# Two routed mixtures in a six-phase decoder kernel: where the rows of a job return to token order

### What does this kernel compute?

```python
# layer 0: shared expert and routed experts of width 176
scores = softmax(x @ W_router); topk_vals, topk_idx = top_k(scores, 2)
h = silu(einsum('td,edh->eth', xf, We_gate)) * einsum('td,edh->eth', xf, We_up)
y_all = einsum('eth,ehd->etd', h, We_down)
out = einsum('etd,te->td', y_all, combine) + shared
# layer 1: no shared expert, width 256, biases, clamped gate
top_vals, top_idx = top_k(h @ router_weight.T + router_bias, 2); top_w = softmax(top_vals)
gate_up = einsum('th,ehj->etj', h, gate_up_proj) + gate_up_proj_bias
act = (clip(up, -7, 7) + 1) * (min(gate, 7) * sigmoid(1.702 * gate))
out = einsum('te,eth->th', scores, einsum('eti,eih->eth', act, down_proj) + down_proj_bias)
```

### What was edited?

Four things, in both mixtures.

- Each row carries a 257th number, the row of `rows_out` it goes to: the token for a first pick, the token plus 4096 for a second, and a row of a part that nobody reads for cleared rows. `xn`, `zero`, `xg` and `rows_in` have 257 columns. GpSimd scatters the first picks of a group, and after the next group's first picks it waits for them, adds 4096 to the column and scatters the second picks. The spare part of `rows_in` grows from 128 to 1024 rows.
- In the job loop the result is no longer stored by SyncE. GpSimd copies the 257th column of a loaded job to a list of integers (`place`) and scatters the result tile to these rows (`take`).
- The last stage has no gathers: SyncE loads 16 times four tiles from `rows_out`, which stands in token order, into 8 slots.
- On TensorE and VectorE the reads of the table stand before the waits of their step; TensorE's for the down matmul stands before the turning matmuls. `shift`, `moved` and the old `homes` are gone.

```diff
@@ SyncE
-                sp.dma_start(rows_in[SPARE:SPARE + P, :], zero[:, :]).then_inc(sems["spare_ready"], 16)
+                sp.dma_start(rows_in[SPARE:SPARE + E * P, :].rearrange("(e p) d -> p e d", p=P), zero[:, E:2 * E, :]).then_inc(sems["spare_ready"], 16)
...
                 def bring(job):
                     wait_past(sp, sems["turned"], job, 4)
+                    wait_past(sp, sems["placed"], job, 4)
...
-                def take(job):
-                    sp.wait_ge(sems["y_ready"], job.n + 1)
-                    sp.dma_start(tiles_out[job.n, :, :], ye[job.i][:, :]).then_inc(sems[f"row_out{job.i}"], 16)
...
                 run_jobs(sp, sync_step)
+                for i in range(2):
+                    sp.wait_ge(sems[f"row_out{i}"], 16 * (NJ // 2))
+                for c in range(GROUPS):
+                    for s in range(PICKS):
+                        n = c * PICKS + s
+                        if n >= SLOTS:
+                            sp.wait_ge(sems["added"], (n - SLOTS + 1) * TPG)
+                        at_row = s * TOKENS + c * TG
+                        sp.dma_start(back[:, n % SLOTS * TPG:(n % SLOTS + 1) * TPG, 0:D],
+                                     rows_out[at_row:at_row + TG, :].rearrange("(t p) d -> p t d", p=P)).then_inc(sems[f"back{n % SLOTS}"], 16)
@@ GpSimd
-                step(nc.gpsimd.memset(zero[:, :], 0.0))
+                step(nc.gpsimd.memset(zero[:, :, 0:D], 0.0))
+                step(nc.gpsimd.iota(token_i[:, 0:TILES], [[P, TILES]], base=0, channel_multiplier=1))
+                step(nc.gpsimd.iota(token_i[:, TILES:TILES + 2 * E], [[P, 2 * E]], base=NOBODY, channel_multiplier=1))
+                step(nc.gpsimd.tensor_copy(xn[:, :, D], token_i[:, 0:TILES]))
+                step(nc.gpsimd.tensor_copy(zero[:, :, D], token_i[:, TILES:TILES + 2 * E]))
...
+                def second_picks(g):
+                    ts = slice(g * TPG, (g + 1) * TPG)
+                    pool.wait_ge(sems[f"first_scattered{g % 2}"], 16 * TPG * (g // 2 + 1))
+                    nc.gpsimd.tensor_scalar(xn[:, ts, D], xn[:, ts, D], float(TOKENS), None, ALU.add).then_inc(sems["second_pick"], 1)
+                    pool.wait_ge(sems["second_pick"], g + 1)
+                    scatter(g, 1, sems["scattered"])
...
                 for g in range(GROUPS):
                     pool.wait_ge(sems["spots_ready"], g + 1)
-                    (8 scatters of group g)
+                    scatter(g, 0, sems[f"first_scattered{g % 2}"])
                     if g + 2 < GROUPS:
                         scale(g + 2)
+                    if g > 0:
+                        second_picks(g - 1)
+                second_picks(GROUPS - 1)
-                (64 gathers into back)
+                def place(n):
+                    pool.wait_ge(sems[f"row_in{n % 4}"], n // 4 * 16 + 16)
+                    if n >= 4:
+                        pool.wait_ge(sems[f"row_out{n % 2}"], (n // 2 - 1) * 16)
+                    nc.gpsimd.tensor_copy(homes[n % 4][:, :], xg[n % 4][:, D:ROW]).then_inc(sems["placed"], 1)
+                def take(n):
+                    pool.wait_ge(sems["placed"], n + 1)
+                    pool.wait_ge(sems["y_ready"], n + 1)
+                    nc.gpsimd.indirect_dma_start(out=rows_out, out_offset=bass.IndirectOffsetOnAxis(ap=homes[n % 4][:, 0:1], axis=0),
+                                                 in_=ye[n % 2][:, :], in_offset=None).then_inc(sems[f"row_out{n % 2}"], 16)
+                for n in range(NJ + 2):
+                    if n < NJ:
+                        place(n)
+                    if n >= 2:
+                        take(n - 2)
@@ VectorE
                 def gate(job):
+                    if clamped:
+                        off = dve.value_load(table[0:1, 1, bass.ds(job.n, 1)], min_val=0, max_val=(E - 1) * F2)
                     dve.wait_ge(sems["gu_ps"], job.n + 1)
                     wait_past(dve, sems["h_ps"], job, 2)
-                        off = dve.value_load(table[0:1, 1, bass.ds(job.n, 1)], min_val=0, max_val=(E - 1) * F2)
...
@@ TensorE
                 def tensor_step(coming, turning, here, turning_h, leaving):
                     if here:
-                        gate_up(here)
+                        gate_up(here, gate_up_place(here))
+                    leave_at = down_place(leaving) if leaving else None
                     if turning:
                         turn(turning)
                     if turning_h:
                         turn_h(turning_h)
                     if leaving:
-                        down(leaving)
+                        down(leaving, leave_at)
```

More of the change, by code:

```diff
@@ L1430 @@
 SPARE = ROWS
+ROW = D + 1
+NOBODY = PICKS * TOKENS
 ALPHA, LIMIT = 1.702, 7.0
@@ L1501, in mixture @@
         held = mem.sbuf(f"{tag}_held", [P, PICKS, TPG, E])
-        shift, moved = mem.sbuf(f"{tag}_shift", [P, E]), mem.sbuf(f"{tag}_moved", [P, PICKS, TILES])
         at = mem.sbuf(f"{tag}_at", [P, TPG, E])
         spot = mem.sbuf(f"{tag}_spot", [P, PICKS, TILES])
-        spots, homes = mem.sbuf(f"{tag}_spots", [P, PICKS, TILES], I32), mem.sbuf(f"{tag}_homes", [P, PICKS, TILES], I32)
+        spots = mem.sbuf(f"{tag}_spots", [P, PICKS, TILES], I32)
+        homes = [mem.sbuf(f"{tag}_homes{i}", [P, 1], I32) for i in range(4)]
         weight = mem.sbuf(f"{tag}_weight", [P, PICKS, TILES])
@@ L1516, in two @@
             return [mem.sbuf(f"{tag}_{name}{i}", shape) for i in range(2)]
-        xg, xgT = [mem.sbuf(f"{tag}_xg{i}", [P, D]) for i in range(4)], two("xgT", [P, KT, P])
+        xg, xgT = [mem.sbuf(f"{tag}_xg{i}", [P, ROW]) for i in range(4)], two("xgT", [P, KT, P])
         gu = two("gu", [P, F2]) if clamped else None
@@ L1607, in scale, with scatter @@
                     nc.gpsimd.tensor_tensor(rstd[:, ts], mv[:, ts, 1], half[:, :], ALU.pow).then_inc(sems["rstd_ready"], 1)
+                def scatter(g, s, landed):
+                    for t in range(g * TPG, (g + 1) * TPG):
+                        nc.gpsimd.indirect_dma_start(out=rows_in, out_offset=bass.IndirectOffsetOnAxis(ap=spots[:, s, t:t + 1], axis=0),
+                                                     in_=xn[:, t, :], in_offset=None).then_inc(landed, 16)
+                def second_picks(g):
[4 more added lines that the diff above has]
+                    scatter(g, 1, sems["scattered"])
                 step.settle()
@@ L1778, in _ @@
                 step(nc.vector.tensor_tensor(idle[:, :], count[:, :], upto[:, E - 1:E].to_broadcast([P, NJ]), ALU.is_ge))
-                step(nc.vector.tensor_scalar(source[:, :], first[:, :], -1.0, float(SPARE), ALU.mult, ALU.add))
+                step(nc.vector.scalar_tensor_tensor(source[:, :], count[:, :], float(P), first[:, :], ALU.mult, ALU.subtract))
+                step.settle()
+                step(nc.vector.tensor_scalar(source[:, :], source[:, :], float(SPARE - (NJ - E) * P), None, ALU.add))
                 step.settle()
@@ L1815, in leave @@
                     i = job.i
+                    if clamped:
+                        off = dve.value_load(table[0:1, 2, bass.ds(job.n, 1)], min_val=0, max_val=(E - 1) * D)
                     dve.wait_ge(sems["y_ps"], job.n + 1)
@@ L1829, in vector_step @@
                         leave(leaving)
[L1831 to L1836, removed]
                 run_jobs(dve, vector_step)
-                for t in range(TILES):
+                for c in range(GROUPS):
                     for s in range(PICKS):
-                        n = t * PICKS + s
+                        n = c * PICKS + s
                         dve.wait_ge(sems[f"back{n % SLOTS}"], 16 * (n // SLOTS + 1))
-                        if s > 0:
-                            dve.wait_ge(sems["added"], n)
-                        nc.vector.scalar_tensor_tensor(x_sb[:, t, :], back[:, n % SLOTS, :], weight[:, s, t:t + 1], x_sb[:, t, :], ALU.mult, ALU.add).then_inc(sems["added"], 1)
+                        for j in range(TPG):
+                            t = c * TPG + j
+                            if s > 0:
+                                dve.wait_ge(sems["added"], (n - 1) * TPG + j + 1)
+                            nc.vector.scalar_tensor_tensor(x_sb[:, t, :], back[:, n % SLOTS * TPG + j, 0:D], weight[:, s, t:t + 1], x_sb[:, t, :],
+                                                           ALU.mult, ALU.add).then_inc(sems["added"], 1)
             @block.scalar
@@ L1992, in turn_h, with down @@
                     last.then_inc(sems["h_ps"], 1)
-                def down(job):
+                def down(job, off):
                     i = job.i
```

54 lines of the change are left out of this document (18 added, 36 removed).

### What does the profiler show before the change?

How to read it: one execution, slowest core, us unless ns; L and a number is a source line. 1 busy time by engine, 2 the same in 40 slices (tenths; PEclk the granted TensorE clock), 3 DMA queues, 4 the chain that set the end, 5 groups by cost and what they waited for, 6 DMA issues and landing times. The chain is left out here.

```text
span 6964.3 us, 201035 instructions
## 1 busy us (share of the span) xinstructions
PE 5747.8 (83%) x68832; PEld 4031.1 (58%) x68833; DVE 5091.3 (73%) x11259; ACT 3753.1 (54%) x7483; POOL 3102.7 (45%) x5159
## 2 busy tenths in 40 slices
PE   5878999879377888888888888888888888688584
PEld 4757888645135555555555555655555555577342
DVE  6966777652357888888888888888888888655564
ACT  2324444302146767666666767676666767477121
POOL 2320000130336666666666666666666666400403
PEclk9989999889689999999999999999999999899697
DMA  1000000112300000000000000000000000001213
GB/s 34 0 17 6 5 5 5 43 49 81 86 18 15 13 16 16 13 16 13 16 13 16 13 16 15 14 16 13 16 13 16 13 16 14 10 13 35 100 63 102
DMA packets 137622, 172.75 MB, mean 25 GB/s; under 512 B 29104, under 2 KB 112144, under 8 KB 136720
## 3 DMA queue, kind: packets, MB, share of 16 engines
q1 hardware_dynamic: 125200, 137.43, 6.4%
q0 software_dynamic: 12288, 33.57, 1.5%
HBM read 128.74 MB, written 42.21 MB: 25 GB/s over the span
## 5 line engine op out<-in xcount | busy, mean ns | idle before, releaser
L2519 DVE TENSOR_TENSOR d_kq<-d_qkv,d_pre 128x512 f32<-128x512 f32 x768 | 567.0, 738 | 207.8 <-ACT d_pre L2743 207.8
L2484 DVE SCALAR_TENSOR_TENSOR d_y<-d_ps_kv,d_head,d_y 128x504 f32<-128x504 f32 (+2 forms) x768 | 561.8, 732 | 53.0 <-ACT d_y L2697 34.6
L2857 PE MATMUL d_ps_kv<-d_xnT,d_wqkv 128*128 (+1 forms) x1024 | 545.9, 659 | 38.4 <-issue 16.6
L1589 POOL MEMSET m_earlier<- 128x64 f32 x2 | 0.3, 152 | 1262.9 <-POOLq L3084 1262.9
L2945 PE MATMUL d_ps_tx<-d_T,d_W 64*64 64x64 f32 x10240 | 447.8, 228 | 107.1 <-ACT d_T L2689 107.1
L2945 PEld LDWEIGHTS d_ps_tx<-d_T,d_W 64*64 64x64 f32 x10240 | 365.9, 138 | 189.1 <-issue 160.1
L2935 PEld LDWEIGHTS d_ps_tx<-d_W,d_NT 64*64 64x64 f32 x10240 | 349.6, 134 | 208.5 <-issue 206.2
L2345 POOL TENSOR_TENSOR d_roots<-d_radicand,d_power 128x20 f32<-128x20 f32 x128 | 459.3, 3588 | 10.0
L2922 PE MATMUL d_ps_level<-d_kq,d_ks 128*64 128x64 f32 x10240 | 441.4, 229 | 0.7 <-ACT d_vT L2660 0.7
L2935 PE MATMUL d_ps_tx<-d_W,d_NT 64*64 64x64 f32 x10240 | 437.8, 225 | 2.7 <-DVE d_W L2566 2.7
L2689 ACT COPY d_T<-d_ps_tx 128x128 f32<-128x128 f32 x640 | 169.8, 265 | 458.3 <-PE d_ps_tx L2935 455.3
(11 more groups left out here) (461 smaller groups left out, 16669.7 us busy)
## 6 DMA issues: line engine op xcount, KB each, us to landing
d_wqkv<-in_d_wqkv SPq DMA_DIRECT2D x128, 384.0 KB, 3.1
m_xg<-m_rows_in SPq DMA_DIRECT2D x144, 128.0 KB, 2.0
m_rows_out<-m_ye SPq DMA_DIRECT2D x144, 128.0 KB, 1.7
b_ctx<-in_ctx SPq DMA_DIRECT2D x64, 128.0 KB, 2.0
d_wg<-in_d_wg SPq DMA_DIRECT2D x128, 64.0 KB, 2.6
x_sb<-in_x SPq DMA_DIRECT2D x8, 512.0 KB, 7.5
m_wgu<-in_m_wgu SPq DMA_DIRECT2D x2, 2048.0 KB
out<-x_sb SPq DMA_DIRECT2D x8, 512.0 KB, 3.5
```

The source lines that it names most:

```text
L2484: ins = nc.vector.scalar_tensor_tensor(out3, in3, head[A.i][:, tap:tap + 1], out3, ALU.mult, ALU.add)
L2519: nc.vector.tensor_tensor(dst, src, by, ALU.mult).then_inc(sems["kq_ready"], 1)
L2857: last = nc.tensor.matmul(ps_qkv[j], wqkv[u.i][:, j, kt, :], xnT[:, kt, tokens(u)], start=(kt == 0), stop=(kt == KT - 1))
```

### What were the times without the change?

| what | us |
|---|---|
| median of 3 runs | 6961.89 (6960.28 to 6986.48) |
| span of the profiled execution, first to last instruction | 6964.3 |
| PE busy | 5747.8 (83%) |
| DVE busy | 5091.3 (73%) |
| ACT busy | 3753.1 (54%) |
| POOL busy | 3102.7 (45%) |

### Faster or slower?

Change in run time: -1.4%.

The changed kernel takes 6872.4 us (median of 4 runs, 6866.6 to 6876.7) beside 6965.2 for the kernel before: a ratio of 0.986, 95% interval 0.985 to 0.988. The forecast was 6872. The profiled span fell from 6964.3 to 6870.7, by 93.6, where my sum was 89.5. That agreement is partly luck: the two largest misses, 16.8 us in the last stages and 15.5 in the job loop of the second mixture, point in opposite directions.

What follows compares the result with a forecast made beforehand. Bounds: GpSimd's gathers in the last stages, a TensorE-ScalarE ring in the first loop, VectorE's stream in the second. -86.8 - 9 - 2 - 2 + 3 + 1 + 6.3 = -89.5 from 6961.9 gave 6872; range 6850 to 6902.

Steps and rivals of the forecast that it cites:

- Last stage, -86.8 forecast: End of both mixtures: plain loads replace 64 gathers each, VectorE's adds then decide; 43.4 us less, twice.
- 0.535: Last stage: us per VectorE add, from two adds taking 1.07 together; 64 adds last 34.2 us.
- Cost nothing, with 17 us of cover: Last stage: eight output stores queue behind load 15 on SyncE, yet the last store still follows the last add.
- Job loop of the first mixture, -9: Table read ahead of the wait brings the ring to TensorE's floor: 64 x (3.015 - 2.87), from -9 to 0.
- The first jobs, -2 in all: First mixture's first four jobs, with cold matmuls, save 0.5 us each by the moved reads.
- Job loop of the second mixture, -2: VectorE-bound loop: -6 from steps with open waits, +4 for the scatter beside VectorE.
- just misses: Second loop: scatter ends 1.68 us after line 1821 starts, line 1803 starts at 1.73; collision priced at 0.05 a job.
- Its rival: The port, 10%: scatter starts 0.1 to 0.3 us later, line 1803 waits; 0.2 each gives 6886, 0.96 gives 6937.
- The -6 for open waits: Second loop: moved reads help only steps with an open wait, 68 x (4.13 - 4.04).
- Moved within a stream stays in it: Second loop: VectorE is bound by its own stream, so moving table reads gains only where waits were open.
- Head, +3.0 and +1: Before normalisation: GpSimd's larger clear delays constants 4.1 us; +3.0 in the second mixture, +1 in the first.
- Routing, +6.3: End of the second routing: 12 scatters queue instead of 8, so first rows load 6.3 us later; hidden in the first.

Runs made afterwards that it cites:

- e3: The changed kernel, but each add of the last stage waits for the add just before it; 6889.6 us, 0.988 of the kernel before.
- e4: The changed kernel with output stores issued by ScalarE, second picks right behind their own group's first, spare rows cleared after the first normalisation; 6871.6 us.
- e1: The kernel before with only VectorE's and TensorE's table reads moved ahead of their waits; 6955.7 us, 0.997 of the kernel before.
- e6: The changed kernel with e2's late scatter and e4's edits to second picks and spare rows, stores left on SyncE; 6859.6 us.
- e7: The changed kernel with e5's moved result and e4's edits to second picks and spare rows, stores left on SyncE; 6849.2 us.
- e8: e7, but VectorE reads the table for the result right behind the issue of the first clamp, ahead of its wait; 6826.3 us.
- e2: The changed kernel, but in the second mixture GpSimd's scatter waits until the first clamp of VectorE's next step is through; 6863.7 us.
- e5: The changed kernel, but in the second mixture VectorE makes the result of job n-2 between second clamp and products of job n; 6853.9 us.

### Why was the prediction right or wrong?

*Last stage, -86.8 forecast, -103.6 measured.* Loads of 512 KB, the first landing and the scatter's round trip were right. What failed is the price of an add: 0.535 came from a row of before in which the second add of a tile waits for the first. In the new order the add before is another tile's, and the wait is for one four adds back. e3 puts the neighbour's wait in and takes 8.9 us more for the 64 adds. The two-add row carried a dependence that the change took away. It was also misread: 1.07 us holds one step from start to start and one whole add of 0.48, so the step was 0.59, the same as e3's steps with two waits, and not the half of 1.07. A right reading of that row would have forecast 37.7 us for 64 adds, further off.

*"Cost nothing, with 17 us of cover" for the eight stores: +4.6.* I costed their place in SyncE's queue, and e4 shows that the queue did not matter. Loads and stores share the DMA engines, and 12.6 MB at the 349 GB/s of the earlier trace rows is 36 us, longer than the 25.4 of the adds and even than the 34.2 that I had forecast. The number was there; I used it for the loads alone.

*Job loop of the first mixture, -9: right* (-8.7), by the step given: TensorE's floor of 2.87, reached by the moved reads alone (e1). *The first jobs, -2 in all: -8.9.* Of it the reads make 5.0 and 2.1 (e1). I counted 0.5 us for each of four jobs; but in the first mixture the clock also rose sooner, 6.5 us behind the first load of rows instead of 17.0 (6.8 in e1), and that turned gate and up matmuls of 2.71 us into fast ones of 1.45 in two jobs. The other 1.9, in the second mixture, is the clock too: one slow job fewer, with the rise at 7.4 us instead of 12.6 (12.7 in e1). The scatter is not the reason: e4, e6, e7 and e8 have it, load the first rows sooner, and rise at 12.0 to 13.0 again. Why the late first rows go with an early rise isn't settled.

*Job loop of the second mixture, -2: +13.5.* Two steps failed. The port collision was named, with its line and its price, and then set at 0.05 because the clamp "just misses". The miss rested on the start of the scatter, 0.30 after the result, a figure from scatters queued one behind another; behind the semaphore of a result it is 0.76, an error nine times the margin. The other half of the reading was wrong the other way: the clamp is not held to the end of the scatter's row. In all 48 stretched steps it ends 0.43, its own length, behind a point 0.77 to 0.79 into the 0.98; the scale of line 1779, which needs 0.19 and ends with its scatter, gives the same 0.77. Its rival had the mechanism, and its first price, 0.2 us each, was near: 0.24 in three steps of four is 0.18, of which e2 gives 0.165 back. The -6 for open waits failed as well: the 0.98 of the earlier trace rows that names TensorE stands as 0.98 "issue" in the changed kernel and in e1. It comes in one step of four, where the loop of four jobs branches back. "Moved within a stream stays in it" was right of this change and wrong as a rule (e8).

*Head, +3.0 and +1: right* (+2.9, +0.9), though the memset's length counted in one more way. VectorE's four-column scale, which takes 0.17 before, ends only when GpSimd's memset ends (6367.65):

```profile
6364.14 3.51 POOL L1600 MEMSET m_zero<- 128x4096 f32 x1
...
6365.65 2.03 DVE L1674 TENSOR_SCALAR m_mv<-m_mv 128x4 f32<-128x4 f32 x1
```

*Routing, +6.3: right* (+6.0), and hidden in the first mixture as said (+0.3).

*Not in the sum:* the first mixture's hand-over, -3.1. With gathers (before and e1) GpSimd stands idle for 6.49 us behind its last gather until the next phase, which starts 4.2 us after the last add; in the changed kernel GpSimd's last transfer is long over and it is 1.1. What GpSimd does in that time no row shows.

### What carries over to other kernels?

Before a duration is taken from a row, ask which wait stands between its instructions, and whether the change keeps it; a pair that depends on each other is not a pitch. A near miss of 0.05 us between two engines is no miss when the start that it is reckoned from was not read in the same place: price the collision, or place the transfer where it didn't collide here, behind the clamp (e2) or in idle time and beside the bias add (e5). Where loads and stores fall together, add their bytes before giving the stores cover in a queue.

### What did the runs show of the hardware?

- A scatter of 128 rows on GpSimd stretched VectorE's one-input clamp from 0.43 to 0.67, while the two-input products keep their 0.42 beside it: in e2 it starts at 6652.94 and the product of 6653.10 takes 0.42. The bias add, with one input in PSUM, keeps its 0.69 (6640.58 above). It also goes the other way round: in the fourth step the clamp starts first (6654.67), and GpSimd's cast of 6654.69 takes 0.44 instead of the 0.20 that it takes in e2, until 0.03 behind the clamp's end. The Trainium skill, "SBUF — State Buffer", section "Who interferes with whom", has this as a lock of the shared port pair, which whoever comes first holds for a whole instruction; the memset row above agrees to 0.03 us, and the clamp is let go 0.2 us before the scatter's row ends. Of an instruction with two SBUF inputs the section says that it contends with a GpSimd instruction that reads SBUF, and it infers that a tensor_tensor takes the pair's read side alone, where making a DMA's descriptors needs the write side. The trace agrees: the product in that row is a tensor_tensor with two and isn't held.
- GpSimd starts a scatter 0.76 us behind the end of a result in the job loop (0.78 behind a clamp, in e2), and 0.28 to 0.30 behind the places in the routing. Which of the waits ahead of it makes the difference was not tried.
- An add of 0.48 us that does not wait for the add before it starts 0.396 behind it, one that does 0.52, and 0.59 where it also has the wait for a load. The Trainium skill, "VectorE: DVE Perf Modes", section "The DRAIN you can't avoid", found no cost of a semaphore after each of eight copies; in this row of adds waiting for the neighbour costs 0.139 us each in the mean, and for it the measurement decides.
